# Cross-attention of a decoder layer: scores in 32-row parts of TensorE, computed a second time with the keys on the rows, and sums taken from columns of ones

### Which function is being tuned?

```python
q = _heads(x @ Wq + bq)
k = _heads(x @ Wk + bk)
v = _heads(x @ Wv + bv)
att = jnp.einsum('bhqd,bhkd->bhqk', q, k) * scale
att = jnp.where(causal[None, None], att, -jnp.inf)
y = jnp.einsum('bhqk,bhkd->bhqd', jax.nn.softmax(att, axis=-1), v)
qc = _heads(x @ Wcq + bcq)
kc = _heads(cross_input @ Wck + bck)
vc = _heads(cross_input @ Wcv + bcv)
attc = jnp.einsum('bhqd,bhkd->bhqk', qc, kc) * scale
y = y + jnp.einsum('bhqk,bhkd->bhqd', jax.nn.softmax(attc, axis=-1), vc)
return y.transpose(0, 2, 1, 3).reshape(x.shape[0], T, C) @ Wp + bp
```

### What does the change do?

Each head of a group takes a row part of its own: 32 of TensorE's rows, of which 8 hold its channels. Scores are computed twice. First with the queries on the PSUM rows (`by_queries`), for the maxima alone; VectorE writes the maxima into an otherwise zero 128x128 tile, TensorE turns it (4 transposes instead of 16), and VectorE adds it to the queries (`qa`), where a row of -1 on the key side subtracts it. Then the scores are computed again with the keys on the PSUM rows (`by_keys`), so that they come out already turned. The two kinds of products are issued in turn, two heads of each, so that four matmuls in succession use four different row parts. ScalarE does one exponential over two banks (128x1024), without a bias and without a sum. The values have eight columns of ones, so that the sums come with the weighted values; they are moved by DMA to the rows of the values, inverted as exp(-ln(sum)), and multiplied in by GpSimd on the result instead of on the weights. Two groups share a bank of the result and a projection. The context keys are padded with zeros to 128 columns. The loop over batches is unrolled.

```diff
-            if i < 2:
-                nc.tensor.matmul(ps[i][:, :], qT[:, P:T], kk[:, 2 * i:2 * i + 2, :], start=True, stop=False, skip_group_check=True)
...
-            for h in range(2):
-                hh = 2 * i + h
-                q1 = hh * T
-                q0 = 2 * HALF + hh * P
-                nc.tensor.transpose(ps[4][:, h * T:h * T + P], p[:, q0:q0 + P], ident[:, :])
-                nc.tensor.transpose(ps[4][:, h * T + P:(h + 1) * T], p[:, q1:q1 + P], ident[:, :])
-                nc.tensor.transpose(ps[5][:, h * P:(h + 1) * P], p[:, q1 + P:q1 + T], ident[:, :])
...
+        def by_queries(n, heads):
+            u = n % GROUPS
+            jobs = ((slice(0, P), slice(0, T), slice(0, T)), (slice(P, T), slice(0, P), slice(T, T + P)),
+                    (slice(T, T + P), slice(KC, KC + CTX), slice(T + P, T + P + CTX)), (slice(T + P, 2 * T), slice(KC, KC + CTX), slice(T + P + CTX, HALF)))
+            return [(i, ps[i][:, out], qs[u][part(i), rows], kz[u][part(i), cols]) for rows, cols, out in jobs for i in heads]
+
+        def by_keys(n, heads):
+            u, a = n % GROUPS, qa[n % 2]
+
+            jobs = ((slice(0, P), slice(0, T), slice(0, T)), (slice(P, T), slice(0, P), slice(T, T + P)),
+                    (slice(KC, KPAD), slice(T + P, 2 * T), slice(T + P, HALF)), (slice(T, KC + CTX), slice(T, T + P), slice(T + P, HALF)))
+            return [(i, ps[4 + i % 2][:, out], kz[u][part(i), cols], a[part(i), rows]) for cols, rows, out in jobs for i in heads]
+
+        def products(first, second):
+
+            for j in range(max(len(first), len(second)) // 2):
+                for jobs in (first, second):
+                    for _, out, left, right in jobs[2 * j:2 * j + 2]:
+                        nc.tensor.matmul(out, left, right, start=(j == 0), stop=False, skip_group_check=True)
...
+            products(by_keys(n - 2, (0, 1)) if weights else [], by_queries(n, (2, 3)) if scores else [])
...
+                for i in range(2 * TILES):
+                    o = nc.tensor.transpose(ps[6][:, i * P:(i + 1) * P], m[:, i // TILES, i % TILES, :], ident[:, :])
...
+            if weights:
+                pe.wait_ge(s["ex01"], n - 1)
+            if scores and n >= 1:
+                pe.wait_ge(s["mx01"], n)
+            products(by_keys(n - 2, (2, 3)) if weights else [], by_queries(n, (0, 1)) if scores else [])
...
+            nc.vector.tensor_reduce(to[:, 0, :, 0], banks[:, :, 0:T], AX_X, ALU.max)
+            nc.vector.tensor_reduce(to[:, 0, :, 1], banks[:, :, T:T + P], AX_X, ALU.max)
+            nc.vector.tensor_reduce(to[:, 1, :, :], banks[:, :, T + P:HALF].rearrange("p i (t k) -> p i t k", t=TILES), AX_X, ALU.max).then_inc(done, 1)
...
+                nc.vector.tensor_tensor(qa[(n - 1) % 2][:, :], qs[(n - 1) % GROUPS][:, :], ps[6][:, :], ALU.add).then_inc(s["qa"], 1)
...
+            nc.scalar.activation(pt[n % 2][:, 2 * half:2 * half + 2, :], g["psum"][:, 4 * HALF:6 * HALF].rearrange("p (i c) -> p i c", i=2),
+                                 ACT.Exp, scale=SCALE).then_inc(done, 1)
...
+                nc.scalar.activation(sums[m % 2][:, :], sums[m % 2][:, :], ACT.Ln).then_inc(s["rln"], 1)
+                act.wait_ge(s["rln"], m + 1)
+                nc.scalar.activation(sums[m % 2][:, :], sums[m % 2][:, :], ACT.Exp, scale=-1.0).then_inc(s["rc"], 1)
```

More of the change, by code:

```diff
@@ L486, in cross_attention @@
[L486 to L495, removed]
@@ L497, in cross_attention @@
-    names = ["zero", "xb", "qps", "qcps", "kcps", "kev", "qev", "qcev", "kcev", "kz", "kcz", "vps", "vev",
-             "sps", "max", "nmx", "exp", "rc", "pn", "tps", "pev", "pv", "yev", "wps", "res"]
+    q = [sb(f"q{i}", [P, 2 * T]) for i in range(2)]
+    k = [sb(f"k{i}", [P, T]) for i in range(2)]
+    kc = sb("kc", [P, B * CTX])
+    kz = [sb(f"kz{u}", [P, KPAD]) for u in range(GROUPS)]
+    qs = [sb(f"qs{u}", [P, 2 * T]) for u in range(GROUPS)]
+    qa = [sb(f"qa{i}", [P, 2 * T]) for i in range(2)]
@@ new lines, in cross_attention @@
+    mx = [sb(f"mx{u}", [P, 2, TILES, P]) for u in range(GROUPS)]
+    pt = [sb(f"pt{i}", [P, HG, HALF]) for i in range(2)]
+    V = [sb(f"V{i}", [P, TILES, XH, XPAD]) for i in range(2)]
+    Vc = [sb(f"Vc{i}", [P, TILES, XH, XPAD]) for i in range(2)]
+    Y = [sb(f"Y{i}", [P, 2 * T]) for i in range(2)]
+    sums = [sb(f"sums{i}", [P, 2 * T]) for i in range(2)]
+    y = [sb(f"y{i}", [P, T]) for i in range(2)]
+    Wq, Wk, Wcq, Wv = (wts[:, i * P:(i + 1) * P] for i in range(4))
+    wp = sb("wp", [P, 2, P])
@@ L499, in cross_attention @@
     s = {n: sem(f"xa_{n}") for n in names}
     block = scope.enter_context(nc.Block())
[L502 to L512, removed]
+    SLOTS = COUNT + 7
+    NIN = 16 * len(xa["loads"])
@@ L520, in _ @@
             sp.dma_start(la["Wqkv"][:, p, :], t["la_wqkv"][0, :, p, :]).then_inc(la["wqkv_in"][p], 16)
-    NIN = 16 * len(xa["loads"])
+        sp.wait_ge(s["zero"], 1)
+        sp.wait_ge(xa["in"], NIN)
+        for u in range(GROUPS):
+            for i in range(HG):
+                row = 32 * i + XD * (u % 2)
+                sp.dma_start(wp[row:row + XD, u // 2, :], t["xa_w"][XPAD * u:XPAD * u + XD, (4 + i) * P:(5 + i) * P]).then_inc(xa["in"], 16)
+        for n in range(SETS):
+            sp.wait_ge(s["oev"], n + 1)
+            if n >= 2:
+                sp.wait_ge(s["yn"], n - 1)
+            for i in range(HG):
+                sp.dma_start(sums[n % 2][32 * i:32 * i + 16, :], Y[n % 2][32 * i + 16:32 * i + 32, :]).then_inc(s[f"sums{n % 2}"], 16)
     @block.tensor
@@ L526, in _ @@
         pe.wait_ge(xa["in"], NIN)
[L527 to L573, removed]
-                else:
[L575 to L584, removed]
@@ L624, in weighted @@
[L624 to L640, removed]
@@ L642, in _, with queries, keys, values @@
-        run(slot)(pe)
+        def queries(b, bank):
+            nc.tensor.matmul(bank[:, 0:T], Wq, X[:, batch(b)], start=True, stop=True)
+            nc.tensor.matmul(bank[:, T:2 * T], Wcq, X[:, batch(b)], start=True, stop=True).then_inc(s["qps"], 1)
+        def keys(b, bank):
+            nc.tensor.matmul(bank[:, 0:T], Wk, X[:, batch(b)], start=True, stop=True).then_inc(s["kps"], 1)
+        def values(b, bank):
+            for i in range(TILES):
+                nc.tensor.matmul(bank[:, i * P:(i + 1) * P], X[:, tokens(b, i)], Wv, start=True, stop=True)
+            nc.tensor.matmul(bank[:, 2 * P:3 * P], ctxT[:, b * P:(b + 1) * P], cw[:, P:2 * P], start=True, stop=True).then_inc(s["vps"], 1)
@@ new lines, in cut_queries, with cut_keys @@
+        def cut_queries(heads, done):
+            for i in heads:
+                o = nc.tensor.matmul(ps[i][:, P:3 * P], identb[:, :], causal[:, 0:2 * P], start=False, stop=True, skip_group_check=True)
+            o.then_inc(done, 1)
+        def cut_keys(done):
+            for i in range(2):
+                o = nc.tensor.matmul(ps[4 + i][:, P:3 * P].rearrange("p (n c) -> p n c", n=2), causal[:, 0:P],
+                                     identb[:, :].rearrange("p (o c) -> p o c", o=1).broadcast_to([P, 2, P]), start=False, stop=True, skip_group_check=True)
+            o.then_inc(done, 1)
@@ new lines, in slot @@
+        def slot(n):
+            u, b = n % GROUPS, n // GROUPS
+            scores, weights = n < COUNT, 0 <= n - 2 < COUNT
+            if weights:
+                pe.wait_ge(s["qa"], n - 1)
+                if n >= 3:
+                    pe.wait_ge(s["ex23"], n - 2)
+            if scores:
+                pe.wait_ge(s["kz"], n + 1)
+                pe.wait_ge(s["qs"], n + 1)
+                if n >= 1:
+                    pe.wait_ge(s["mx23"], n)
+            products(by_keys(n - 2, (0, 1)) if weights else [], by_queries(n, (2, 3)) if scores else [])
+            if scores:
+                cut_queries((2, 3), s["s23"])
+            if weights:
+                cut_keys(s["st01"])
+            if 0 <= n - 1 < COUNT:
+                last, of = (n - 1) % GROUPS, (n - 1) // GROUPS
+                if last == 0 and of < B - 1:
+                    pe.wait_ge(s["qev"], 2 * (of + 2))
+                if last == 1 and of >= 2:
+                    pe.wait_ge(s["res"], of - 1)
+                if last == 2 and of < B - 1:
+                    pe.wait_ge(s["kev"], of + 2)
+                if last == 3 and of < B - 1:
+                    pe.wait_ge(s["vev"], of + 2)
+                pe.wait_ge(s["mx01"], n)
+                pe.wait_ge(s["mx23"], n)
+                m = mx[(n - 1) % GROUPS]
+                for i in range(2 * TILES):
+                    o = nc.tensor.transpose(ps[6][:, i * P:(i + 1) * P], m[:, i // TILES, i % TILES, :], ident[:, :])
+                o.then_inc(s["tr"], 1)
+            if 0 <= n - 3 < COUNT:
+                weighted(n - 3, (0,))
+            if weights:
+                pe.wait_ge(s["ex01"], n - 1)
+            if scores and n >= 1:
+                pe.wait_ge(s["mx01"], n)
```

(186 more changed lines are left out.)

181 lines of the change are left out of this document (42 added, 139 removed).

### Where does the old version spend its time?

One profiled execution on the slowest core, in us unless ns is written; L12 is line 12 of the kernel. 1 busy time (PEld: TensorE's weight loads), 2 busy tenths in 40 slices (PEclk: granted clock), 3 DMA queues, 4 the chain that ended last, 5 costly groups with the idle time before them and its releaser, 6 DMA issues. The chain is left out here.

```text
span 1190.5 us, 45166 instructions
## 1 busy us (share of the span) xinstructions
PE 1088.7 (91%) x17822; PEld 873.8 (73%) x17822; DVE 912.1 (77%) x2068; ACT 827.8 (70%) x2261; POOL 606.1 (51%) x541
## 2 busy tenths in 40 slices
PE   7667999996899999999999999999999999999974
PEld 3544555554788888888888888888888888888853
DVE  4964877674888888888888888888888888888822
ACT  2115887772667777777787777787777778777753
POOL 3313743343655565556666556556556655556620
PEclk9787999998999999999999999999999999999986
DMA  3002000001443444334434454345443345334310
GB/s 99 1 1 99 1 1 0 0 0 42 121 112 97 128 130 114 101 101 130 123 101 118 108 137 106 96 113 135 127 103 100 104 134 129 106 99 113 86 35 18
DMA packets 159340, 103.23 MB, mean 87 GB/s; under 512 B 14080, under 2 KB 157568, under 8 KB 159296
## 3 DMA queue, kind: packets, MB, share of 16 engines
q1 hardware_dynamic: 159296, 102.64, 32.4%
HBM read 70.49 MB, written 25.82 MB: 81 GB/s over the span
## 5 line engine op out<-in xcount | busy, mean ns | idle before, releaser
L1234 POOL TENSOR_TENSOR la_qk<-la_qk,la_rn 128x512 f32<-128x512 f32 x192 | 200.2, 1043 | 262.6 <-ACT la_rn L1307 260.9
L1224 POOL TENSOR_TENSOR la_qk<-la_t 128x512 f32<-128x512 f32 x192 | 245.0, 1276 | 90.7 <-DVE la_t L1182 90.7
L1049 PE MATMUL psum<-la_Wqkv,la_xs 128*128 128x256 f32 x768 | 203.8, 388 | 26.4 <-DMA la_xs<-Z 14.8
L1181 DVE TENSOR_TENSOR la_t<-psum,la_tab 128x512 f32<-128x512 f32 x192 | 132.6, 690 | 71.5 <-PE psum L1049 69.1
L1049 PEld LDWEIGHTS psum<-la_Wqkv,la_xs 128*128 128x128 f32 x768 | 141.6, 191 | 56.4 <-issue 27.8
L1256 ACT COPY la_V<-psum 128x256 f32<-128x256 f32 x192 | 71.0, 370 | 110.2 <-PE psum L1054 109.5
L1190 DVE TENSOR_REDUCE la_sf<-la_sq 128x8 f32<-128x512 f32 x192 | 130.1, 678 | 15.1 <-ACT la_sq L1278 15.1
L1278 ACT ACTIVATE la_sq<-psum 128x512 f32<-128x512 f32 x192 | 114.1, 594 | 28.1 <-DVE la_t L1182 18.0
L1182 DVE TENSOR_TENSOR la_t<-psum,la_tab 128x512 f32<-128x512 f32 x192 | 130.7, 681 | 0.0
L1054 PEld LDWEIGHTS psum<-la_Wqkv,la_xs 128*128 128x128 f32 x768 | 116.9, 192 | 10.2
L1054 PE MATMUL psum<-la_Wqkv,la_xs 128*128 128x128 f32 x768 | 117.5, 276 | 0.0
(11 more groups left out here) (195 smaller groups left out, 2356.1 us busy)
## 6 DMA issues: line engine op xcount, KB each, us to landing
la_VW<-la_VD SPq DMA_DIRECT2D x384, 128.0 KB, 2.8
la_VD<-la_V SPq DMA_DIRECT2D x96, 256.0 KB, 2.1
la_Wqkv<-in_la_wqkv SPq DMA_DIRECT2D x48, 192.0 KB, 2.9
la_Wo<-in_la_wo SPq DMA_DIRECT2D x48, 64.0 KB, 2.4
la_W<-in_la_w SPq DMA_DIRECT2D x6, 341.0 KB, 3.1
la_xs<-Z SPq DMA_DIRECT2D x24, 64.0 KB, 1.9
la_xf<-Z SPq DMA_DIRECT2D x24, 64.0 KB, 2.0
la_xs<-Z SPq DMA_DIRECT2D x24, 63.8 KB, 2.0
```

The costliest lines, as they stand in the source:

```text
L1049: o = nc.tensor.matmul(ps[0][:, i * 2 * P:(i + 1) * 2 * P], xs[:, i * P:(i + 1) * P], Wqkv[:, p, 0:2 * P], start=True, stop=True)
L1181: nc.vector.tensor_tensor(t1[a][:, :], ps[0][:, :], tab[:, bass.ds(j // B * 2 * HALF, HALF)], ALU.mult).then_inc(s["t1"], 1)
L1224: nc.gpsimd.tensor_tensor(swap(qk[p % 4]), swap(t1[a]), swap(t2[a])[:, :, ::-1, :], ALU.add).then_inc(s["rot"], 1)
L1234: nc.gpsimd.tensor_tensor(heads(qk[p % 4][:, :]), heads(qk[p % 4][:, :]), bc(rn[a][:, :], LD), ALU.mult).then_inc(s["qk"], 1)
```

### How long did it take before?

| what | value |
|---|---|
| median of 3 runs | 1188.52 us (1183.85 to 1191.09) |
| the profiled execution | 1192.25 us, span 1190.5 us, granted clock 0.967 |
| first scores of the cross-attention (L594) | start at 107.3 us |
| last projected batch added (L671) | starts at 279.6 us |
| 175 to 205 us, busy | PE 28.2, DVE 20.7, ACT 23.5, POOL 10.3 us of 30; granted clock 1.00 |
| 235 to 265 us, busy | PE 29.3, DVE 22.3, ACT 24.2, POOL 12.1 us of 30; granted clock 1.00 |
| 385 to 1190 us, busy | PE 766.9, DVE 639.7, ACT 605.1, POOL 444.3 us of 805 |

### What was predicted before the run?

TensorE was taken to bound the cross-attention; sixteen slots, each from about 10.3 to 7.9 us, would save 38 us, less about 4 at the start and 4 at the end: net 30, giving 1158 us, range 1138 to 1182.

### Faster or slower?

Run time went down by 3.6%.

The changed kernel takes 1145.02 us (median of 4 runs, 1141.85 to 1147.08) against 1188.62 us for the kernel before, a ratio of 0.9635 with a 95% interval of 0.9598 to 0.9673: 43.6 us less. The prediction was 1158 us with a range of 1138 to 1182.

A forecast was written before the change was run, and what follows sets the result against it.

The forecast's parts named there:

- That TensorE bounds the stage and its savings count one for one: Cross-attention: TensorE busy 28 to 29 of every 30 us before, so what the stage saves shortens the kernel equally.
- The products of both sets of scores at 3.5 us a slot: Score matmuls of a slot, 64 records in four row parts: 3.5 us taken, between 2.2 and 4.7, over 6 without overlap.
- The other terms: Rest of a 7.9 us slot: masks 0.9, four transposes 0.5, weighted values 1.3, projections 0.7, waits for exponentials about 1 us.
- A longer start: Start of the stage: VectorE and GpSimd clear more buffers before the first maxima, costing about 4 us.
- A longer end: End of the stage: sums by DMA, logarithm, exponential and two GpSimd passes before the last projection, costing about 4 us.
- The sum: Whole kernel: sixteen slots save 38 us, start and end cost about 4 us each, net 30 us.
- The strongest way to the other side: Score products: row-part weight loads don't overlap, slot 11 us, kernel about 1208 us; slower by over 1% had chance 0.09.

### Why the kernel became faster, and by more than predicted

The main cause: TensorE bounds the cross-attention before and after, and a slot of its software pipeline, one per group of four heads, went from 10.28 us (two batches of four groups between 176.1 and 258.3 us) to 6.52 us (twelve slots between 129.52 and 207.72 us). Of the 3.76 us, by one slot of each trace, 1.3 come from twelve transposes fewer, 1.2 from weighted values with four heads in four column parts instead of two at a time, 0.7 from work done once a batch and waits, and 0.6 from the scores. Although these are computed twice, they cost 3.59 us with masks instead of 4.18. That last item carries the change: with the same instructions ordered so that only two row parts take turns the kernel took 1180.68 us, which gives back 35.7 of the 43.6 us (about 22 by the lost overlap, the rest with a granted clock that stays at 0.50 for longer), and with one row part at a time it took 1307.17 us in its single run, slower than the kernel before. The column parts count too: with the second piece of the weighted values ordered head by head the kernel took 1154.90 us, 9.9 more. What the transposes and the once-a-batch work gave is read from the traces; no run takes it away by itself.

**That TensorE bounds the stage and its savings count one for one: right in the main.** In the changed kernel TensorE is busy for 86.4 of the 91 us between 122 and 213 us. Adding twelve transposes a slot, 1.31 us each time, made the kernel 16.7 us slower, which is 80% of 16 x 1.31 us; the rest went into a wait for the exponentials. VectorE and ScalarE stay below, busy for 51 us each of these 91, 3.7 us a slot where 4.2 and 4 to 4.5 were expected.

**The products of both sets of scores at 3.5 us a slot, bounded by 2.2 and over 6: the idea was right, the size was wrong.** They take 2.60 us, 1.30 for each half slot, when two heads' products by keys and two heads' products by queries alternate. This is the term that made the forecast too high. The estimate took 18.5 ns per record from the 64x32 matmuls of the local layers and scaled it by the columns to load, which gave 75 ns a record and 4.7 us, and 3.5 us was a choice between that and the lower bound of 2.2, which goes by the 0.86 us from one 512-column matmul's start to the next; by the busy time of 0.54 us a record it would have been 2.7. The 64 records of a slot came through at 41 ns each. The loads of different row parts overlap as well: 452 of them, 185 ns each in the profile, kept the loading busy for 72 ns apiece, while 396 loads of the products by queries went on beside them. The products are within a quarter of what their longest columns need: 640 columns at 1.67 ns, the rate of the 512-column matmuls of before (one starts at 203.77 us, what follows it at 204.63), are 1.07 us. Run one behind the other the 2304 columns of a half slot would take an estimated 3.84 us, so the four parts bring a factor of 3.84/1.30 = 2.95. With one row part at a time, where only the matmuls at the seams overlap, a half slot took 6.67 us at a granted clock of 0.50, about 3.3 at the full one, which is 2.6 times as long. The Trainium skill, TensorE: Matmul & The Clock Gate, section "Part 3: Packing small matmuls — row/col tiling", gives 3.07 as measured for four row tiles of 32 rows and 512 columns; the trace comes near it with 2.95, or 2.6 by the run with one part at a time.

**The other terms: 7.9 us a slot forecast, 6.52 measured.** The products account for 0.9 of the 1.4 us. The four transposes (0.53 against 0.5), the masks (0.99 with the gaps around them against 0.9) and the once-a-batch work (0.87 against 0.7) were close. The remaining 0.5 lie in the weighted values and the waits: 1.3 us and about 1 us were allowed, and both together took 1.53 us, because the exponential of 1024 elements, 1.02 us, runs while TensorE does transposes and weighted values.

**A longer start, as more buffers are cleared, 4 us: not there in that form.** In the changed kernel the maxima are first subtracted from the queries 18.3 us after the stage's first matmul; in the kernel before, the first group's sums were inverted after 18.2 us. These are not the same step, so this compares them only roughly. The first scores start 5.8 us behind the stage's first matmul, and in the kernel before 6.8 us (at 105.2 us; the start at 107.3 in the table of times before is a later one). Inside the start there is a cost that the forecast didn't name: the granted clock is 0.53 on average from 104 to 122 us, and until 119 us the scores are only the products by queries, in two row parts. In the kernel before, with scores in the full array, it was 1.00 from 110 us on, but for a dip around 123 us. With eight full-array matmuls put in front the clock was 1.00 for the first scores, but it fell after a wait of 2.1 us for VectorE, and the total, 1141.91 us, doesn't separate from 1145.02. So what that low clock costs by itself stays open.

**A longer end, 4 us: 8 us.** From the last subtraction of maxima to the last projected batch it is 21.7 us (213.0 to 234.7), and in the kernel before, from the last inversion of sums to the same point, 13.8 us (266.3 to 280.1). Nearly all of the 7.9 us between them is the chain after the last result, 10.5 us against 2.9 (277.2 to 280.1). Of the 10.5 us 3.8 us are a wait for the sums to arrive by DMA, 1.3 the logarithm and the exponential, 2.0 two passes of GpSimd, and 2.1 the projection at a granted clock that had fallen to 0.50 in the 8 us of waiting. The start and end together cost what the forecast allowed, 8 us, by luck: each was off by 4, in opposite directions.

**The sum:** between the first and the last group by these marks the stage lost 149.7 (116.6 to 266.3) - 96.1 (116.9 to 213.0) = 53.6 us, and the end gave 7.9 back, which leaves 45.7; the medians differ by 43.6. The forecast was 38 - 8 = 30. The miss of the slot was larger than the sum shows: 16 x 3.76 us would be 60, but only fifteen slots lie between the marks, and the kernel before took 9.98 us on average in them, not 10.28, as its first slots are shorter.

**The strongest way to the other side, loads into row parts that don't overlap, 11 us a slot and 1208 us: it didn't occur,** but the run with one row part at a time shows that the danger was real. It needs only another order of the same instructions, and it was underpriced: 1307.17 us, since the clock goes down as well. Its 6 us also counted one load for each of the 32 products of a slot; the profile has 64, 12 us at 189 ns each.

### What carries over to other kernels?

A contraction that is small can be cheaper computed twice in row parts than once in the full array with copies to be turned; what decides is that matmuls in succession use different parts, so interleave independent products until all four parts take turns. Price such products by the columns of the longest member of each round plus a quarter (here 1.30 us against 1.07), and then every transpose and every narrow piece of the slot by its own rows. Look at the granted clock too: with two parts in turn it cost some 10 us besides the lost overlap, with one part more than the overlap itself. At the ends of a pipeline that became shorter, look for chains of small steps with nothing beside them: here they cost 8 of 54 us.

### What did the runs show of the hardware that was not expected?

The granted clock doesn't follow busy time alone. With two row parts in turn TensorE was busy for 23.7 of 24 us (122 to 146 us) at 0.50; with one row part at a time for 95.2 of 96 us (104 to 200 us). In the changed kernel the clock rose to 1.00 at about 122 us, 3 us after products by keys joined those by queries at 119.1 us and all four parts were in use. The Trainium skill, TensorE: Matmul & The Clock Gate, section "Part 1: The HAM clock gate", names the array's recent activity as what releases the throttle; these runs show that busy time in the profile's rows isn't a sufficient sign of it. That the order is the cause of the longer low stretch is shown by the runs that differ in it alone (a granted clock of 0.937 to 0.949 over the whole execution in ten with two parts, 0.960 to 0.963 in four with all four parts), how the chip weighs it isn't: with two parts the clock also stood at 1.00 from 150 us on, and why it rose there stays open. What made the clock fall at the start is open too. Each time TensorE had just waited: 1.6 us in the changed kernel, 2.3 us with two parts in turn, 2.1 us behind the eight full-array matmuls, where two sets of products in two row parts had just run at 1.00; no run takes that wait away.
